# The start of a two-layer transformer kernel: roots, high copies, query spread and filler matmuls rearranged

## The chip, the cores and the metric

One Trainium2 chip with two dies of four cores; the kernel runs on all 8 cores at once. Every core has TensorE (PE, with its weight loads PEld), VectorE (DVE), ScalarE (ACT), GpSimd (POOL) and SyncE (SP), which issues most DMAs. The metric is the device time of one execution in microseconds (us), that of the slowest core.

## The reference

```python
xn = _layernorm(x)                                   # x: (2, 1024, 128)
# attention: 16 heads of 8, with biases and rotation
q, k, v = proj(wq, bq), proj(wk, bk), proj(wv, bv)
q = q * cos + rotate_half(q) * sin;  k = k * cos + rotate_half(k) * sin
attn = softmax(q @ k.T / sqrt(8));   a = (attn @ v) @ wo.T + bo
# second layer on the same xn: 8 heads of 128, 8 experts per head
gate_v, gate_o = top2_gates(sel_v_w), top2_gates(sel_o_w)   # sigmoid, top 2, normalised
v2 = einsum('bshep,bshe->bhsp', xn @ v_w, gate_v)
ctx = softmax(q2 @ k2.T / sqrt(128)) @ v2
out = x + a + einsum('bshep,hepd->bsd', ctx * gate_o, o_w)
```

## The kernel before

Each core takes one of the two sequences of 1024 tokens and a quarter of its queries: 8 token tiles of 128, of which the core's own queries are the first two. All matrices are float32. Products that need the accuracy are made of a high part (fp32r) and a low part.

The work has four stages.

- **Start.** SyncE loads x in two halves and the weights `w_in_s`. VectorE finds mean and variance per half (L1021 to L1030), ScalarE the square root (`find_roots`, L477), VectorE makes `xn` (L1036). PE transposes it (`turn_tokens`, L713), ScalarE copies it to `xt` (`move_tokens`, L483), and PE projects keys and queries onto banks that already hold the bias (`put_bias` L693, `project_keys` L722) and values and gate logits (`project_values` L732, items "I"). PE fills its waits with transposes of the identity into a bank that nobody reads (`keep_warm`, L688). VectorE rotates queries and keys (L1053 to L1081); ScalarE writes their high parts into padded slots of 32 (`round_queries`, `round_keys`, L470 to L507), VectorE the low parts (L1088, L1096); PE transposes the slots (L747, L758), and ScalarE copies keys to `k_t` (L510) and spreads queries into `q_t` (L451, L459), whose other rows GpSimd has zeroed.
- **First maxima.** The 16 heads go in 4 groups. For every group, 8 score products (items "X", L824) are reduced by VectorE to a maximum per query (L1164), which is transposed (`turn_rows`, L831) and written by ScalarE as one more row of `q_t` (`put_rows`, L573). The list `BEFORE` puts the 8 products of group 0 and 2 of group 1 before the first beat, and the other items between them.
- **Beats.** 32 beats (4 groups by 8 key tiles). A beat has 4 score matmuls in two banks (L983), two exponentials on ScalarE (L627), 8 records of head products (L968), and what the table `BESIDE` puts beside it: one maxima product, a key or query piece ("K", "G", "Q"), and from beat 17 on the second layer's first head. VectorE computes the expert gates in 13 parts beside the first beats (`gate_part`).
- **Second layer.** Eight steps, one per head, with value products, scores, context and outputs (L809 to L811, L912); the result is stored at the end.

Every engine runs its list in program order. `BEFORE`, `BESIDE` and `FRONT` are lists written by hand; a fill number `ST_AT` follows from them, and the single banks `st_at` (three of them) are taken in that order: PE waits for ScalarE to have freed the fill three before. The double banks `d_at` (two pairs) are freed by VectorE in the same way.

Of the kernel before, what the change touches and what calls it, by code (L numbers as in the profile page):

```python
# [10 lines left out]
F32 = mybir.dt.float32  # L11
# [40 lines left out]
WARM = 24  # L52
# [3 lines left out]
EARLY, LATE, GATE_PACE = 17, 20, 1.15  # L56

# [8 lines left out]
def first_layer_fillers():  # L66
# [4 lines left out]
    before = maxima[:per + LEAD]  # L71
    between = [("I", 4), ("I", 6), ("K", 1, 0), ("K", 1, 1), ("F", 0), ("F", 1), ("Q", 0), ("K", 2, 0), ("Q", 1), ("K", 2, 1)]
    for n, item in enumerate(between):
        before.insert(1 + 2 * n, item)
# [13 lines left out]
    for b, item in ((2, ("G", 3)), (5, ("K", 3, 0)), (8, ("K", 3, 1)), (11, ("Q", 2)), (14, ("Q", 3))):  # L88
        beside[b].append(item)
# [4 lines left out]
FRONT = [("I", 0), ("I", 2), ("G", 0), ("K", 0, 0), ("K", 0, 1)]  # L94
# [27 lines left out]
def number_fills():  # L122
# [4 lines left out]
    def count(item):  # L127
        if item[0] in "XBVMNOCD":
            d[item] = len(d)
        if item[0] in "IGKFQSAT":  # L130
            st[item] = len(st)
# [5 lines left out]
    st["rows", 0] = len(st)  # L137
# [26 lines left out]
def build(nc, x, w_in, wo_t, b_in, turns, rest_in, wqk, wv, wo, out):  # L164
# [6 lines left out]
    def sem(name):  # L171
# [37 lines left out]
    b_in_s, one_row = sb(front, "b_in_s", [P, 2 * P]), sb(front, "one_row", [P, P])  # L209
    eps_s, quarter = sb(front, "eps_s", [P, 1]), sb(front, "quarter", [P, NT])  # L210
# [5 lines left out]
                       + 2 * NT * HD1 + NT * 12 + 1)  # L216
# [54 lines left out]
    b_loaded, root_ready = sem("b_loaded"), sem("root_ready")  # L271
    xs_hi_made, x_split, ones_put = sem("xs_hi_made"), sem("x_split"), sem("ones_put")
# [46 lines left out]
    def _(pool):  # L319
# [12 lines left out]
        pool.memset(one_row[0:1, :], 1.0).then_inc(bias_put, 1)  # L332
# [10 lines left out]
        pool.memset(m_pad[:, :, :], 0.0).then_inc(blanks_made, 1)  # L343
# [21 lines left out]
        pool.memset(xs_lo[0:1, :].bitcast(F32), 0.0).then_inc(x_split, 1)  # L365

# [71 lines left out]
    def _(act):  # L438

        act.dma_start(b_in_s[0:1, :], b_in.rearrange("(a n) -> a n", a=1)).then_inc(b_loaded, 16)  # L440
# [13 lines left out]
        def spread_wide():  # L454

            act.wait_ge(q_turned_wide, 1)
            for j in range(GH):
# [4 lines left out]
        def halves(buf, off, tiles):  # L462
            return buf[:, tiles, :, 1 + off * HD1:1 + (off + 1) * HD1]

        def round_queries():
# [3 lines left out]
                q = tok[:, 0:NQ, QRY:QRY + P].rearrange("p t (h e) -> p t h e", e=HD1)  # L469
                act.activation(halves(qs, 0, slice(0, NQ)).bitcast(F32R), q, ACT.Copy).then_inc(q_hi_made, 1)  # L470
                act.activation(halves(qs, 2, slice(0, NQ)).bitcast(F32R), q, ACT.Copy).then_inc(q_hi_made, 1)
# [22 lines left out]
        for k in range(2):  # L494
            find_roots(k)
            move_tokens(k)
        move_projected(0)
        round_queries()
        move_projected(2)

        def round_keys(c):
# [3 lines left out]
            k = tok[:, ts, KEY:KEY + P].rearrange("p t (h e) -> p t h e", e=HD1)  # L505
            act.activation(halves(ks, 0, ts).bitcast(F32R), k, ACT.Copy).then_inc(k_hi_made, 1)
            act.activation(halves(ks, 1, ts).bitcast(F32R), k, ACT.Copy).then_inc(k_hi_made, 1)  # L507
# [30 lines left out]

        def round_tokens(part):

            if part == 0:
                act.activation(x_hi[:, :], xt[:, :], ACT.Copy).then_inc(x_hi_made, 1)
            elif part == 1:
                act.activation(xs_hi[:, :], xt[:, :], ACT.Copy).then_inc(xs_hi_made, 1)
            else:
                act.wait_ge(xs_hi_made, 1)
                act.activation(xs_hi[0:1, :], ident[0:1, 0:1].broadcast_to([1, S]), ACT.Copy).then_inc(ones_put, 1)
# [21 lines left out]
        def put_rows(g):  # L569

            bank = drain(("rows", g))
            for j in range(GH):
                ins = act.activation(q_t[j * SLOT:j * SLOT + 1, g, j, :], bank[j * SLOT:j * SLOT + 1, 0:QS], ACT.Copy)  # L573
                if j == GH - 1:
                    ins.then_inc(st_freed, 1)
# [42 lines left out]
        for n, item in enumerate(BEFORE):  # L618
            beside([item])
            if item == ("K", 2, 0):  # L620
                find_chances()
        put_rows(0)
        for b in range(BEATS):
# [8 lines left out]
            if 1 <= b <= 3:  # L632
                round_tokens(b - 1)
# [41 lines left out]
    def _(pe):  # L675
        pe.wait_ge(ident_made, 1)
# [28 lines left out]
        pe.wait_ge(bias_put, 1)  # L705
# [45 lines left out]
        def turn_keys(g, k):  # L751
            if g == 0:

                pe.wait_ge(k_hi_made, 2 * k + 2)
# [7 lines left out]
        keep_warm(6)  # L762
        pe.wait_ge(q_hi_made, 2)
# [571 lines left out]
```

## Time and profile before

| what | us |
|---|---|
| median of 3 runs (lowest to highest) | 283.88 (283.87 to 283.9) |
| the profiled execution | 283.61 |
| its span on the slowest core (all 8: 280.3 to 281.8) | 281.8 |
| busy: PE, PEld | 264.4, 204.0 |
| busy: DVE, ACT, POOL | 213.6, 160.2, 162.9 |

The span runs from the first to the last instruction of the core; the profiled execution's own time has some 1.8 us around it. The busy shares are means over stages that have different limits, so each stage is read by itself.

### The profile page before, as it was taken

The page shows a single profiled execution, that of the slowest core. Times are in us where ns is not written, and L with a number is a line of the kernel's source. Part 1 is how long each engine was busy: PE and PEld are TensorE (multiplying, and loading weights), DVE is VectorE, ACT ScalarE, POOL GpSimd, SP SyncE. Part 2 cuts the span into 40 slices and gives each one's busy share as a digit, 9 for nine tenths or more (in the row PEclk, how much of TensorE's full clock was granted, in tenths as well). Part 3 has the DMA queues.
Part 4 walks back from the last instruction along what each step waited for, and adds up shares of the span by engine and source line. Part 5 has one row for each costly group of instructions (what it writes and reads, how often), then busy time and mean ns, then how long its engine had stood idle before and what let it go on. Part 6 is the DMA issues. An engine that isn't in the chain of part 4 may idle for free.

```text
span 281.8 us, 4473 instructions; the slowest of 8 cores (280.3 to 281.8 us)
## 1 busy us (share of the span) xinstructions
PE 264.4 (94%) x1492; PEld 204.0 (72%) x1492; DVE 213.6 (76%) x613; ACT 160.2 (57%) x394; POOL 162.9 (58%) x116
## 2 busy tenths in 40 slices
PE   7978958999998999999999999999999999999882
PEld 7666844565565656888888888888888888888771
DVE  4686939999674537757987987988888888888476
ACT  2187679877959863744653653653653563551700
POOL 3285009330800751398597687777868859549770
PEclk9799979999999999999999999999999999999998
DMA  5610000020000100222112012022022002002000
GB/s 121 171 73 2 1 0 2 0 77 0 0 2 0 65 13 0 79 73 74 37 41 74 6 73 74 3 74 74 0 76 77 0 1 77 1 0 74 2 0 19
DMA packets 3480, 10.84 MB, mean 38 GB/s; under 512 B 385, under 2 KB 898, under 8 KB 3330
## 3 DMA queue, kind: packets, MB, share of 16 engines
q1 hardware_dynamic: 3312, 10.49, 12.3%
q8 instruction: 12, 0.20, 0.3%
q14 instruction: 10, 0.08, 0.1%
q10 hardware_dynamic: 146, 0.07, 0.1%
HBM read 10.43 MB, written 0.13 MB: 37 GB/s over the span
## 4 chain that ended last, share of the span: by engine, by line
PE 80%; ACT 8%; POOL 4%; issue 4%; DMA 1%; DVE 1%; POOLq 0%; DVEq 0%; ACTq 0%
PE psum L809 14%; PE psum L811 14%; PE psum L810 14%; PE psum L912 7%; PE psum L983 7%; PE psum L968 6%; PE psum L824 5%; PE psum L873 2%; PE psum L688 2%; ACT q_t L573 2%; POOL p_sum L416 2%; DMA raw_o<-in_wo 1%; DVE acc L1189 1%; PE psum L722 1%; ACT prob L627 1%
## 5 line engine op out<-in xcount | busy, mean ns | idle before, releaser
L587 ACT ACTIVATE prod<-psum,gates 128x128 f32<-128x128 f32 x192 | 54.6, 371 | 47.5 <-PE psum L811 47.5
L1189 DVE SCALAR_TENSOR_TENSOR v_f<-psum,gates,v_f 128x128 f32<-128x128 f32 x256 | 69.6, 343 | 6.5 <-PE psum L811 6.5
L809 PE MATMUL psum<-wv_hi,x_hi 128*128 128x512 f32 x128 | 57.0, 445 | 1.1 <-ACT q_t L573 1.1
L811 PE MATMUL psum<-wv_lo,x_hi 128*128 128x512 f32 x128 | 50.5, 394 | 0.0
L810 PE MATMUL psum<-wv_hi,x_lo 128*128 128x512 f32 x128 | 50.3, 393 | 0.0
L1164 DVE TENSOR_REDUCE max_pad<-psum 128x1 f32<-128x1024 f32 x32 | 38.4, 1217 | 11.5 <-PE psum L824 11.2
L627 ACT ACTIVATE prob<-psum 128x512 f32<-128x512 f32 x64 | 34.5, 596 | 14.0 <-PE psum L983 13.6
L1187 DVE TENSOR_SCALAR v_f<-psum,gates 128x128 f32<-128x128 f32 x64 | 19.5, 347 | 26.4 <-PE psum L811 26.3
L369 POOL TENSOR_TENSOR wv_lo<-raw_v,wv_hi 128x1024 fp32r<-128x1024 f32 x8 | 19.2, 2396 | 31.0 <-ACT wv_hi L553 21.7
L399 POOL TENSOR_TENSOR part<-prod 128x768 f32<-128x768 f32 x16 | 29.5, 1841 | 10.9 <-ACT prod L587 10.9
L1189 DVE SCALAR_TENSOR_TENSOR acc<-psum,go,acc 128x128 f32<-128x128 f32 x128 | 34.5, 343 | 1.5 <-PE psum L811 0.7
L912 PE MATMUL psum<-prob,v_f 128*128 128x256 f32 x128 | 32.5, 379 | 0.0
L416 POOL TENSOR_TENSOR p_sum<-prob 128x1024 f32<-128x1024 f32 x8 | 19.1, 2384 | 22.5 <-ACT prob L649 16.9
L983 PEld LDWEIGHTS psum<-q_t,k_t 128*128 128x128 f32 x128 | 18.5, 197 | 17.5 <-ACT prob L627 7.0
L983 PE MATMUL psum<-q_t,k_t 128*128 128x256 f32 x128 | 26.1, 320 | 4.7 <-ACT q_t L573 3.5
L809 PEld LDWEIGHTS psum<-wv_hi,x_hi 128*128 128x128 f32 x128 | 24.1, 188 | 8.1 <-DVE go L1228 2.1
L649 ACT ACTIVATE prob<-psum 128x512 f32<-128x512 f32 x32 | 19.2, 608 | 18.3 <-PE psum L811 18.1
L811 PEld LDWEIGHTS psum<-wv_lo,x_hi 128*128 128x128 f32 x128 | 24.0, 188 | 5.6
L810 PEld LDWEIGHTS psum<-wv_hi,x_lo 128*128 128x128 f32 x128 | 24.1, 189 | 4.0
L912 PEld LDWEIGHTS psum<-prob,v_f 128*128 128x128 f32 x128 | 23.7, 189 | 3.8
L824 PE MATMUL psum<-k_t,q_t 128*128 128x512 f32 x64 | 22.1, 428 | 0.7 <-ACT k_t L510 0.7
L1216 DVE TENSOR_REDUCE m_pad<-psum 128x1 f32<-128x1024 f32 x16 | 19.5, 1219 | 3.6 <-PE psum L873 3.6
(154 smaller groups left out, 471.1 us busy)
## 6 DMA issues: line engine op xcount, KB each, us to landing
raw_v<-in_wv SPq DMA_DIRECT2D x8, 512.0 KB, 4.1
raw_o<-in_wo SPq DMA_DIRECT2D x8, 512.0 KB, 4.0
wqk_s<-in_wqk SPq DMA_DIRECT2D x1, 1024.0 KB, 7.8
x_all<-in_x SPq DMA_DIRECT2D x2, 256.0 KB, 4.0
w_in_s<-in_w_in SPq DMA_DIRECT2D x1, 256.0 KB, 5.3
out<-acc SPq DMA_DIRECT2D x1, 128.0 KB, 1.7
rest_s<-in_rest_in SPq DMA_DIRECT2D x1, 69.0 KB, 3.1
turns_s<-in_turns ACTq DMA_DIRECT2D x1, 64.0 KB, 5.1
```

The lines of the kernel that those rows point to most:

```text
L399: ins = pool.tensor_tensor(part2[:, :, :, :], prod[:, ts, 0:2, :], prod[:, ts, 2:4, :], ALU.add)
L416: ins = pool.tensor_tensor(p_sum[:, :], prob[:, slots[0], :], prob[:, slots[1], :], ALU.add)
L587: ins = act.activation(prod[:, t, e, :], bank[:, e * P:(e + 1) * P], ACT.Copy, scale=gates[:, col:col + 1])
L627: act.activation(prob[:, b % PROBS, k * HALF:(k + 1) * HALF], drain(("beat", b, k)), ACT.Exp, scale=SCALE1).then_inc(st_freed, 1)
L809: pe.matmul(bank, l_hi, r_hi, start=True, stop=False)
L810: pe.matmul(bank, l_lo, r_hi, start=False, stop=False)
L811: return pe.matmul(bank, l_hi, r_lo, start=False, stop=True)
L824: ins = pe.matmul(bank[:, cols], q_t[:, g, j, t * P:(t + 1) * P], k_t[:, g, cols], start=True, stop=True)
L912: ins = pe.matmul(pv[:, 0:QS], v_f[s % 2][:, t, :], prob[:, (2 * s + k // 2) % PROBS, at:at + QS], start=t == 0, stop=t == NT - 1)
L983: ins = pe.matmul(bank[:, c * QS:(c + 1) * QS], k_t[:, g, t * P:(t + 1) * P], q_t[:, g, 2 * k + c, :], start=True, stop=True)
L1164: ins = dve.tensor_reduce(max_pad[:, g, t, j, 0:1], d_at(n), AX_X, ALU.max)
L1189: ins = dve.scalar_tensor_tensor(out=outs[side], in0=src, scalar=g, in1=outs[side], op0=ALU.mult, op1=ALU.add)
```

## The change

The change rewrites the order of the first 40 us and a few instructions in it.

- ScalarE finds both square roots before it copies the first tokens. A one-column exponential (`primed`) after that copy loads the table for exponentials there.
- The two high copies of queries, and the two of each half of the keys, are made by one instruction that reads its source twice. Rotated queries and keys stay where they are made, instead of going to `tok`.
- VectorE instead of ScalarE spreads the queries of group 0 (4 copies of 32 partitions), and writes 2 of the 4 rows of maxima of group 0. ScalarE's spread of groups 1 and 2 moves behind the fourth maxima product ("W").
- All four value projections, the first row turn and the gate exponentials stand among the first maxima. K(2,0), K(2,1), Q(0) and Q(1) move from there into beats 0, 1, 4 and 7.
- The rounding of `xt` to `x_hi` and `xs_hi` moves from beats 1 and 2 to the start; the row of ones is set by GpSimd.
- PE's fillers are matmuls of zeros (`m_pad`, zeroed by VectorE) instead of transposes of the identity, in other numbers and places. The bias products use all 128 rows (127 of them zero) instead of one.

```diff
-    before = maxima[:per + LEAD]
+    before = [maxima[0], ("I", 0), maxima[1], ("I", 2), maxima[2], ("I", 4), maxima[3], ("I", 6), ("W",), maxima[4],
+              ("K", 1, 0), maxima[5], ("K", 1, 1), maxima[6], maxima[7], ("F", 0), ("rows", 0), maxima[8],
+              maxima[9], ("F", 1)]
-    for b, item in ((2, ("G", 3)), (5, ("K", 3, 0)), (8, ("K", 3, 1)), (11, ("Q", 2)), (14, ("Q", 3))):
+    for b, item in ((0, ("K", 2, 0)), (1, ("K", 2, 1)), (2, ("G", 3)), (4, ("Q", 0)), (5, ("K", 3, 0)), (7, ("Q", 1)), (8, ("K", 3, 1)), (11, ("Q", 2)), (14, ("Q", 3))):
-FRONT = [("I", 0), ("I", 2), ("G", 0), ("K", 0, 0), ("K", 0, 1)]
+FRONT = [("K", 0, 0), ("K", 0, 1)]
...
-        pool.memset(m_pad[:, :, :], 0.0).then_inc(blanks_made, 1)
+        act.wait_ge(bias_put, 1)
...
+        def both_high(buf, tiles, at):
+            pair = buf[:, tiles, :, 1 + at * HD1:1 + (at + 2) * HD1]
+            return pair.rearrange("p t h (a e) -> p (t h) a e", a=2).bitcast(F32R)
...
-                act.activation(halves(qs, 0, slice(0, NQ)).bitcast(F32R), q, ACT.Copy).then_inc(q_hi_made, 1)
-                act.activation(halves(qs, 2, slice(0, NQ)).bitcast(F32R), q, ACT.Copy).then_inc(q_hi_made, 1)
+                act.activation(both_high(qs, slice(0, NQ), 1), q, ACT.Copy).then_inc(q_hi_made, 1)
...
-        for k in range(2):
-            find_roots(k)
-            move_tokens(k)
-        move_projected(0)
+        find_roots(0)
+        find_roots(1)
+        move_tokens(0)
+        act.activation(primed[:, :], eps_s[:, :], ACT.Exp)
+        move_tokens(1)
-        move_projected(2)
...
-            act.activation(halves(ks, 0, ts).bitcast(F32R), k, ACT.Copy).then_inc(k_hi_made, 1)
-            act.activation(halves(ks, 1, ts).bitcast(F32R), k, ACT.Copy).then_inc(k_hi_made, 1)
+            act.activation(both_high(ks, ts, 0), k, ACT.Copy).then_inc(k_hi_made, 1)
...
-        round_keys(0)
-        act.wait_ge(zeros_made, 1)
-        spread(0, drain(("G", 0))).then_inc(st_freed, 1)
-        round_keys(1)
+        for c in range(2):
+            round_keys(c)
+            if c == 0:
+                round_tokens(0)
-        spread_wide()
...
-                act.activation(xs_hi[0:1, :], ident[0:1, 0:1].broadcast_to([1, S]), ACT.Copy).then_inc(ones_put, 1)
+        pool.memset(xs_hi[0:1, :].bitcast(F32), 1.0).then_inc(ones_put, 1)
-            for j in range(GH):
+            for j in range(GH if g else GH // 2):
...
-            if item == ("K", 2, 0):
+            if item == ("I", NT - 2):
                 find_chances()
-        put_rows(0)
+            if item == ("K", 1, 1):
+                round_tokens(1)
+            if item[0] == "rows":
+                put_rows(0)
+            if item[0] == "W":
+                spread_wide()
...
-                pe.transpose(place[:, 0:P], ident[:, :], ident[:, :])
+                pe.matmul(place[:, 0:P], m_pad[:, 0, :], m_pad[:, 0, :], start=True, stop=True)
-            row = b_in_s[0:1, KEY:width].rearrange("p (a n) -> p a n", a=1).broadcast_to([1, copies, width])
-            pe.matmul(bank[:, 0:copies * width], one_row[0:1, :], row, start=True, stop=False)
+            row = b_in_s[:, KEY:width].rearrange("p (a n) -> p a n", a=1).broadcast_to([P, copies, width])
+            pe.matmul(bank[:, 0:copies * width], one_row[:, :], row, start=True, stop=False)
...
-        put_bias(keys_at[1], NT // 2, QRY)
+        keep_warm(WARM_MORE)
         turn_tokens(0)
-        keep_warm(4)
+        put_bias(keys_at[1], NT // 2, QRY)
         project_keys(0)
+        keep_warm(2)
         turn_tokens(1)
-        project_values(0)
+        keep_warm(4, tokens_at[0])
         project_keys(1)
-        project_values(2)
+        keep_warm(10)
...
-        keep_warm(6)
-        turn_queries(0, fill(("G", 0))).then_inc(st_filled, 1)
+        turn_queries(0, tokens_at[0]).then_inc(q_turned_first, 1)
...
-        keep_warm(6, tokens_at[0])
+        keep_warm(3, st_at(2))
...
+                if g == 0:
+                    pe.wait_ge(rows_shared, 1)
...
+        dve.memset(m_pad[:, :, :], 0.0).then_inc(pad_made, 1)
+        dve.memset(b_in_s[:, :], 0.0).then_inc(bias_put, 1)
+        then(dve.memset(one_row[:, :], 0.0))
+        dve.memset(one_row[0:1, :], 1.0).then_inc(bias_put, 1)
...
-        dve.tensor_tensor(q4, qa, qb, ALU.add).then_inc(q_rotated, 1)
+        dve.tensor_tensor(qa, qa, qb, ALU.add).then_inc(q_rotated, 1)
-            dve.tensor_tensor(heads(keys[:, ts, :]), heads(turn_a[:, ts, :]), heads(turn_b[:, ts, :]),
+            dve.tensor_tensor(turn_a[:, ts, :], turn_a[:, ts, :], turn_b[:, ts, :], ALU.add).then_inc(k_rotated, 1)
...
+        dve.wait_ge(q_turned_first, 1)
+        for j in range(GH):
+            rows = slice(j * SLOT, (j + 1) * SLOT)
+            ins = dve.tensor_copy(q_t[rows, 0, j, :], tokens_at[0][rows, 0:QS])
+        ins.then_inc(q_spread_first, 1)
...
+            for j in range(GH // 2, GH):
+                row = slice(j * SLOT, j * SLOT + 1)
+                ins = dve.tensor_copy(q_t[row, 0, j, :], st_at(n)[row, 0:QS])
+            ins.then_inc(rows_shared, 1)
```

In the rows below "L" numbers are those of each kernel, so the same instruction has another number in the changed one. The first place is PE from its start to the turn of the queries. Before:

```order
L688 MATMUL psum<-ident 128x128 x24
L693 MATMUL psum<-b_in_s,one_row 128x512
L693 MATMUL psum<-b_in_s,one_row 128x256
L693 MATMUL psum<-b_in_s,one_row 128x512
L713 MATMUL psum<-ident,xn 128x128 x4
L688 MATMUL psum<-ident 128x128 x4
L722 MATMUL psum<-w_in_s,xt 128x256 x2
L722 MATMUL psum<-w_in_s,xt 128x128 x2
L713 MATMUL psum<-ident,xn 128x128 x4
L732 MATMUL psum<-w_in_s,xt 128x256 x2
L722 MATMUL psum<-w_in_s,xt 128x128 x4
L732 MATMUL psum<-w_in_s,xt 128x192 x2
```

PE at the same place, after the change:

```order
L692 MATMUL psum<-m_pad 128x128 x14
L697 MATMUL psum<-b_in_s,one_row 128x512
L697 MATMUL psum<-b_in_s,one_row 128x256
L692 MATMUL psum<-m_pad 128x128 x6
L718 MATMUL psum<-ident,xn 128x128 x4
L697 MATMUL psum<-b_in_s,one_row 128x512
L727 MATMUL psum<-w_in_s,xt 128x256 x2
L727 MATMUL psum<-w_in_s,xt 128x128 x2
L692 MATMUL psum<-m_pad 128x128 x2
L718 MATMUL psum<-ident,xn 128x128 x4
L692 MATMUL psum<-m_pad 128x128 x4
L727 MATMUL psum<-w_in_s,xt 128x128 x4
```

Six fillers now stand ahead of the first transposes, the third bias product behind them, and the value projections (L732 before) are gone from this place.

The second place is ScalarE from the first root to the copy of the first keys. Before:

```order
L477 ACTIVATE root<-mv,eps_s 128x4
L483 ACTIVATE xt<-psum 128x512
L477 ACTIVATE root<-mv,eps_s 128x4
L483 ACTIVATE xt<-psum 128x512
L489 ACTIVATE tok<-psum 128x2x256
L470 ACTIVATE qs<-tok 128x32x8
L471 ACTIVATE qs<-tok 128x32x8
L489 ACTIVATE tok<-psum 128x2x192
L506 ACTIVATE ks<-tok 128x64x8
L507 ACTIVATE ks<-tok 128x64x8
L451 ACTIVATE q_t<-psum 32x256 x4
```

ScalarE at the same place, after the change, down to the copy of the keys:

```order
L483 ACTIVATE root<-mv,eps_s 128x4 x2
L489 ACTIVATE xt<-psum 128x512
L503 ACT_TABLE_LOAD
L503 ACTIVATE primed<-eps_s 128x1
L489 ACTIVATE xt<-psum 128x512
L477 ACTIVATE qs<-q_turned 128x32x16
L520 ACTIVATE ks<-xn 128x64x16
L511 ACTIVATE x_hi<-xt 128x1024
L520 ACTIVATE ks<-xn 128x64x16
L523 ACTIVATE k_t<-psum 128x512 x2
```

The second root stands ahead of the first copy, the spread (L451 before) is gone, and the table load and `x_hi` are new here.

The third place is PE from the last two maxima products before the first row turn on. Before:

```order
L824 MATMUL psum<-k_t,q_t 128x512 x2
L786 MATMUL psum<-xt,form_s 128x256 x2
L824 MATMUL psum<-k_t,q_t 128x512 x2
L758 MATMUL psum<-ident,ks 128x128 x4
L831 MATMUL psum<-ident,max_pad 128x128 x2
L983 MATMUL psum<-q_t,k_t 128x256 x4
L824 MATMUL psum<-k_t,q_t 128x512 x2
L983 MATMUL psum<-q_t,k_t 128x256 x4
```

PE there, after the change:

```order
L783 MATMUL psum<-k_centred,wqk_s 128x128 x4
L838 MATMUL psum<-ident,max_pad 128x128 x2
L831 MATMUL psum<-k_t,q_t 128x512 x4
L783 MATMUL psum<-k_centred,wqk_s 128x128 x4
L992 MATMUL psum<-q_t,k_t 128x256 x4
L831 MATMUL psum<-k_t,q_t 128x512 x2
L764 MATMUL psum<-ident,ks 128x128 x4
L992 MATMUL psum<-q_t,k_t 128x256 x4
```

The row turn (L831 before, L838 after) now stands ahead of the ninth and tenth maxima products, and the key transposes (L764) beside the first beat.

## Rows read from the trace of the kernel before

**Rows 1.** Page, 40 slices of the span: granted clock in tenths.

```profile
PEclk9799979999999999999999999999999999999998
```

**Rows 2.** Chain of waits, first 42 us: start, length in us, what.

```profile
6.91 2.55 PE psum L693 x6
...
10.09 0.60 ACT xt L483
...
10.74 2.93 PE psum L722 x8
...
15.26 0.98 PE psum L722 x8
...
22.87 0.70 PE psum L824 x2
...
24.22 0.46 PE psum L824 x2
...
25.79 0.44 PE psum L758 x4
...
27.96 0.89 PE psum L778 x8
...
30.66 0.88 PE psum L786 x4
...
33.16 1.28 ACT L534
```

**Rows 3.** Timeline, PE fillers: start, length, line, what, count; core 5.

```profile
1.53 5.38 PE L688 MATMUL psum<-ident 128*128 128x128 f32 x24 [1.53 <-POOL ident L330]
...
16.73 0.82 PE L688 MATMUL psum<-ident 128*128 128x128 f32 x6
```

**Rows 4.** The same fillers, first part, on core 2.

```profile
1.53 4.45 PE L688 MATMUL psum<-ident 128*128 128x128 f32 x24 [1.53 <-POOL ident L330]
```

**Rows 5.** Windows, core 5: window, length, busy PE PEld DVE ACT POOL, PEclk, DMA, GB/s.

```profile
10.00:11.00 1.00, 0.75 (x6) 0.52 (x5) 0.03 (x1) 0.78 (x2) 0.00 (x0) 0.86 0.99 262
...
14.00:15.00 1.00, 1.00 (x7) 0.81 (x5) 1.00 (x5) 0.57 (x1) 1.00 (x1) 0.93 0.86 341
...
34.00:38.00 4.00, 0.90 (x8) 0.58 (x5) 1.53 (x2) 3.95 (x10) 0.00 (x0) 1.00 0.00 0
38.00:42.00 4.00, 3.82 (x20) 3.03 (x20) 1.70 (x3) 2.49 (x6) 0.00 (x0) 0.57 0.00 0
```

**Rows 6.** Timeline of VectorE and ScalarE, first 23 us; idle before it in brackets.

```profile
10.97 0.18 DVE L1032 RECIPROCAL rstd<-root 128x4 f32<-128x4 f32 x1 [2.19 <-ACT root L477]
...
11.43 1.11 DVE L1036 TENSOR_SCALAR xn<-x_all,mv,rstd 128x128 f32<-128x128 f32 x4
...
12.92 0.42 DVE L1053 TENSOR_TENSOR q_turned<-psum,turns_s 128x256 f32<-128x256 f32 x1 [0.38 <-PE psum L722]
...
16.30 0.42 DVE L1096 TENSOR_TENSOR qs<-tok,qs 128x256 fp32r<-128x256 f32 x1
...
18.21 0.69 DVE L1081 TENSOR_TENSOR tok<-xn,turn_b 128x512 f32<-128x512 f32 x1
18.45 1.51 ACT L451 ACTIVATE q_t<-psum 32x256 fp32r<-32x256 f32 x4
...
19.99 0.70 ACT L506 ACTIVATE ks<-tok 128x512 fp32r<-128x512 f32 x1
```

**Rows 7.** Timeline around the first maxima and the first beat.

```profile
23.68 6.90 DVE L1164 TENSOR_REDUCE max_pad<-psum 128x1 f32<-128x1024 f32 x6 [2.26 <-PE psum L824]
...
36.62 1.51 ACT L573 ACTIVATE q_t<-psum 1x256 fp32r<-1x256 f32 x4
...
38.18 1.22 PE L983 MATMUL psum<-q_t,k_t 128*128 128x256 f32 x4 [3.29 <-ACT q_t L573]
...
40.30 1.23 DVE L1164 TENSOR_REDUCE max_pad<-psum 128x1 f32<-128x1024 f32 x1 [4.77 <-PE psum L824]
...
41.70 1.06 ACT L542 ACTIVATE x_hi<-xt 128x1024 fp32r<-128x1024 f32 x1
```

**Rows 8.** Windows, beats 0 to 8.

```profile
38.20:55.30 17.10, 15.81 (x113) 9.74 (x113) 14.89 (x16) 14.41 (x28) 8.57 (x4) 0.91 0.00 1
```

**Rows 9.** Timeline, PE, score matmuls of two successive beats.

```profile
65.69 0.74 PE L983 MATMUL psum<-q_t,k_t 128*128 128x256 f32 x4
...
67.40 0.74 PE L983 MATMUL psum<-q_t,k_t 128*128 128x256 f32 x4
```

More of the change, by code:

```diff
@@ L50 @@
 LEAD = 2
-WARM = 24
+WARM, WARM_MORE = 14, 6
 ROWS_BEAT = NT - 2
 EARLY, LATE, GATE_PACE = 17, 20, 1.15
+GATE_SKIP, GATE_AHEAD = 99, 0
 def second_layer_order(h):
@@ L70, in first_layer_fillers @@
     per = NQ * GH
-    before = maxima[:per + LEAD]
-    between = [("I", 4), ("I", 6), ("K", 1, 0), ("K", 1, 1), ("F", 0), ("F", 1), ("Q", 0), ("K", 2, 0), ("Q", 1), ("K", 2, 1)]
-    for n, item in enumerate(between):
-        before.insert(1 + 2 * n, item)
+    before = [maxima[0], ("I", 0), maxima[1], ("I", 2), maxima[2], ("I", 4), maxima[3], ("I", 6), ("W",), maxima[4],
+              ("K", 1, 0), maxima[5], ("K", 1, 1), maxima[6], maxima[7], ("F", 0), ("rows", 0), maxima[8],
+              maxima[9], ("F", 1)]
     rest = maxima[per + LEAD:]
@@ L129, in count @@
             d[item] = len(d)
-        if item[0] in "IGKFQSAT":
+        if item[0] in "IGKFQSAT" or item[0] == "rows":
             st[item] = len(st)
@@ L136, in number_fills @@
         count(item)
-    st["rows", 0] = len(st)
     for b in range(BEATS):
@@ L493, in _, with round_tokens @@
         act.wait_ge(root_ready, 1)
-        for k in range(2):
-            find_roots(k)
-            move_tokens(k)
-        move_projected(0)
-        round_queries()
-        move_projected(2)
+        find_roots(0)
[3 more added lines that the diff above has]
+        move_tokens(1)
+        round_queries()
+        def round_tokens(part):
+            if part == 0:
+                act.wait_ge(x_moved, 2)
+                act.activation(x_hi[:, :], xt[:, :], ACT.Copy).then_inc(x_hi_made, 1)
+            else:
+                act.activation(xs_hi[:, :], xt[:, :], ACT.Copy).then_inc(xs_hi_made, 1)
         def round_keys(c):
@@ L537, in find_chances @@
                            scale=-1.0).then_inc(ex_made, 1)
[L539 to L546, printed above, removed]
-                act.activation(xs_hi[0:1, :], ident[0:1, 0:1].broadcast_to([1, S]), ACT.Copy).then_inc(ones_put, 1)
         def round_early(h, k):
@@ L616, in beside @@
                     move_queries(item[1])
-        for n, item in enumerate(BEFORE):
+        for item in BEFORE:
             beside([item])
-            if item == ("K", 2, 0):
+            if item == ("I", NT - 2):
                 find_chances()
-        put_rows(0)
+            if item == ("K", 1, 1):
[4 more added lines that the diff above has]
+                spread_wide()
         for b in range(BEATS):
@@ L959, in _ @@
                 "S": scores, "R": context, "N": turn_sums, "O": outputs, "C": turn_first, "D": project_first,
-                "K": turn_keys, "F": make_forms, "Q": project, "G": spread_queries, "I": project_values}
+                "K": turn_keys, "F": make_forms, "Q": project, "G": spread_queries, "I": project_values, "rows": turn_rows}
         def head_products(b):
@@ L972, in _ @@
         for item in BEFORE:
-            work[item[0]](*item[1:])
-        turn_rows(0)
+            if item[0] != "W":
+                work[item[0]](*item[1:])
         for b in range(BEATS):
@@ L1047, in table @@
                 [P, tiles.stop - tiles.start, NH1, hi - lo])
-        keys, queries = tok[:, :, KEY:KEY + P], tok[:, 0:NQ, QRY:QRY + P]
         def turn(source, by_cos, by_sin, tiles):
@@ L1069, in turn_keys @@
             turn(projected(t), heads(turn_a[:, ts, :]), heads(turn_b[:, ts, :]), ts).then_inc(k_read, 1)
-        q4 = heads(queries)
         qa, qb = heads(q_turned[:, 0, :].rearrange("p (t n) -> p t n", n=P)), heads(q_turned[:, 1, :].rearrange("p (t n) -> p t n", n=P))
@@ L1262, in beside, with share_rows @@
                     work[item[0]](*item[1:])
+        def share_rows():
+            n = ST_AT["rows", 0]
+            dve.wait_ge(st_filled, n + 1)
+            for j in range(GH // 2, GH):
+                row = slice(j * SLOT, j * SLOT + 1)
+                ins = dve.tensor_copy(q_t[row, 0, j, :], st_at(n)[row, 0:QS])
+            ins.then_inc(rows_shared, 1)
         part = 0
-        for item in BEFORE:
+        shared = BEFORE.index(("rows", 0))
+        for n, item in enumerate(BEFORE):
             if item[0] == "X":
                 key_maxima(*item[1:])
+            if n == shared:
+                share_rows()
+            if item[0] == "X" and n > shared + GATE_SKIP:
+                gate_part(part)
+                part += 1
         for b in range(BEATS):
             beside(BESIDE[b])
-            while part < GATE_PARTS and int(part * GATE_PACE) <= b:
+            while part < GATE_PARTS and int((part - GATE_AHEAD) * GATE_PACE) <= b:
                 gate_part(part)
```

42 lines of the change are left out of this document (22 added, 20 removed).

## The prediction

> **What bounds the kernel now.** I read the page first: the granted clock is full in most slices and at 7 tenths in two, the second slice of 7 us and the sixth [rows 1]. The chain of waits then says what sets the time. After 38 us it is nearly all PE, and nothing there has a fixed time of its own: every load and every item waits for a step before it. So what comes earlier at 38 us should come earlier at the end. I therefore cut the first part at three moments of core 5: T = 12.92, VectorE's first work on the projected queries [rows 6]; M = 22.87, the first maxima product [rows 2]; B = 38.18, the first beat [rows 7]. The rest, from B to the profiled execution's own time of 283.61, is 245.43 us.
>
> Up to T PE is last: fillers to 6.91, bias products for 2.55, then the first projections, which take 2.93 us for 768 columns where the second ones take 0.98 for 512 [rows 2]. That is the clock: from 10.7 to 14.1 us it is at 1.2 GHz (the means of 0.86 and 0.93 are the two ends of that stretch) [rows 5]. Before it fell PE had run the bias products, which use one of 128 rows, and eight transposes. It falls again at 38, after four microseconds in which PE was busy for 0.90 [rows 5]. From T to M VectorE and ScalarE pass queries and keys to and fro, with a spread of 1.51 us on ScalarE in the middle [rows 6]. From M to B VectorE reduces at 1.15 us each (6.90 for 6) [rows 7], then ScalarE is last with a table load of 1.28 us [rows 2], the gate exponentials, three copies and four rows (1.51 us); PE waits 3.29 us for it [rows 7].
>
> **Start to T.** The second root no longer stands behind the first copy, so VectorE doesn't wait 2.19 us for it, and the second half of `xn`, done at 12.54, is done at about 10.35 [rows 6]. That isn't last: PE comes later. PE can start when `m_pad` is zeroed instead of at 1.53; not before 0.7, I take 1.0. A matmul of 128 columns that is no transpose leaves two records (the 4 instructions of the first projections are 8 records), so 14 fillers are 28 records. At 1.2 GHz a record takes (6.91 - 1.53)/24 = 0.224 us [rows 2, 3]: 6.3, to 7.3. The bias columns ahead of the transposes are 768 of 1280: 2.55 x 0.6 = 1.5, to 8.8. Six more fillers, 12 records at the higher clock (half of 0.224), 1.3: to 10.1. Four transposes 0.45 and the third bias product 1.0 bring 11.6, while ScalarE's copy of 0.60 ends near 11.4. The first 512 columns now take 0.98 instead of two thirds of 2.93: T = 12.6. So the many fillers pay back most of what the clock gives; the gain up to here is 0.3. The four VectorE memsets end before x arrives, and the bias load starts some 0.5 later but is used only at 7.3.
>
> **T to M, 9.95 before.** VectorE's order stays: low part of the queries at T + 3.4 (16.30), second addition at T + 5.3 (18.21), done at T + 6.0 [rows 6]. ScalarE's high copies of half of the keys are one instruction of 1024 elements, for which I take the 1.06 of `x_hi` [rows 7] against two of 0.70; bounds 0.9 and 1.4. It does the first half to T + 4.6, `x_hi` to T + 5.6, and is free when the second half comes at T + 6.0; it is done at 7.1. VectorE's last low part ends at 7.8. The last key transposes (0.6) and the copy (0.60) give T + 9.1. Beside them VectorE spreads the queries, 4 casts of 256 columns: 0.34 to 0.42 each by its own 256-column work [rows 6], 1.5 in sum, T + 9.3. PE's ten fillers (20 records, 2.2 us) end at T + 5.6 and the query turns at T + 6.4, just ahead of the first keys at T + 6.6, so they cost nothing at 2.4 GHz; at 1.2 GHz they would cost about 2. M = 12.6 + 9.3 = 21.9, against 22.87.
>
> **M to B, 15.31 before.** First reduction at M + 0.8, eight at 1.15: M + 10.0. The row turn stands directly behind: 0.4. Then PE has two maxima products (0.46 each), the second forms (0.89) [rows 2] and 0.2 of handshakes: M + 12.4. VectorE's two rows and ScalarE's two (0.75) end near 11.2 and 11.9, ahead of that. ScalarE has from M + 1.4 on four value copies (2.1), exponentials (0.9), the wide spread (2.4), two key copies, `xs_hi`, one form (2.9 in sum): 9.7, so it is free for the rows within 0.7 of their arrival. The table load goes to a place where ScalarE waits for PE's second transposes. GpSimd gets the tokens' split early. B = 21.9 + 12.4 = 34.3, that is 3.9 earlier.
>
> **From B on.** Beats 0 to 8 took 17.1 us, with VectorE busy for 14.9, ScalarE for 14.4 [rows 8]. PE's own pace is 1.71 a beat (65.69 to 67.40) [rows 9]; eight are 13.7, and the old items bring 0.9. The four moved items are 2 x 0.44 + 2 x 0.88 = 2.6 on PE [rows 2], so PE alone now needs 17.2. ScalarE gets 3.4 (two copies of 0.6, four of 0.55) and loses 3.2 (`x_hi`, `xs_hi`, the ones). In return the clock is full: the gap of 3.29 ahead of B is mostly gone. I take 17.4, 0.3 more than before; bounds 16.5 and 19.7. From beat 8 on the work is the same.
>
> Sum: 34.3 + 245.4 + 0.3 = 280.0 on the profile's footing. The median of the runs, 283.88, is 0.27 above the profiled execution, so I predict 280.3. Less than 0.2% (0.57 us) can't be told from no change.
>
> **A rule against the trace.** The fillers on core 5 were transposes, and its clock rose all the same: in the core 2 trace the 24 fillers took 4.45 us where core 5 needed 5.38, so the clock there rose amid transposes alone [rows 3, 4]. The Trainium skill (TensorE: Matmul & The Clock Gate, part 4 on transposes) says that transposes don't count as activity for the clock. The trace disagrees. By that rule matmuls of zeros would raise the clock sooner than transposes did, and the time would be that of the first rival.
>
> **Rivals.**
> 1. *The clock rises during the first fillers on every core.* The fillers start 0.5 us earlier and are full matmuls. With the rise at about 4, 13 records run at 0.224 and 15 at 0.112: 1.7 to 5.6, T = 10.9, just above the floor that `xn` sets. All else stays: 1.7 less, 278.6. For it: core 2 rose there [rows 4]. Against: core 5 didn't, and the slowest core counts, and each core has its own moment.
> 2. *The beats take it back.* PE, ScalarE and VectorE are each near 85 to 100% of beats 0 to 8, so the 2.6 us of moved PE work may come on top instead of into gaps: 17.1 + 2.6 = 19.7, 282.6. For it: VectorE is busy for 14.9 of 17.1 with maxima and gates. Against: PE's busy time there was stretched by the low clock.
> 3. *Slower: zeros don't hold the clock.* If matmuls of zeros leave the clock at 1.2 GHz from the start to M, the six fillers cost 1.3 more, the bias products 2.6, the projections 2, and the 2, 4, 10 and 3 fillers behind T another 2 to 4: M comes near 31, B at 43, the end at 289. It decides from the point at which the start loses more than 3.6, about the price of three quarters of that. Against: the identity is zero in 127 of 128 places, and the clock rose on it.
> 4. *Nothing to measure:* a new wait in one place (the spread on VectorE, the shared rows) of some 3.5 us. Nothing on the lists is that long.
>
> **How the numbers follow.** Forecast 0.52, rival 1 0.25, rival 2 0.14, rival 3 0.04, rival 4 0.05, shared between no change (0.03) and a little slower (0.01) or faster. Faster 0.92, same 0.03, slower 0.05. The range reaches from a bit below rival 1 (T to M may be 0.6 better by the bounds) to rival 2: 278.0 to 282.6. The forecast's own range is 279.3 to 281.3.
>
> **What would show it.** Right: a granted clock of 1.00 in the windows 10 to 14 and 34 to 42 on the slowest core; T near 12.6, M near 21.9, B near 34.3; beats 0 to 8 in 17 to 18; ScalarE's table load with a wait of PE behind it. T near 11 is rival 1. T right and beats near 19.7 is rival 2. A clock of 0.50 around 8 to 12 us is rival 3. The prediction is wrong if B comes early and the end doesn't, for then something after B has a time of its own.

## The result, and the profile after

The changed kernel takes 279.76 us (279.42 to 279.94, four runs) against 283.88 (283.87 to 283.9): a ratio of 0.9854, 95% interval 0.9837 to 0.9871, so 4.1 us faster. The profiled execution took 279.90, its span on the slowest core is 278.1 (all eight: 276.0 to 278.1). Three single executions of the experiments below, at 296, 308 and 308 us, ran with cores of one die at a lower granted clock, and the medians and ranges given there are without them.

The page's row of the granted clock, which answers to [rows 1]:

```profile
PEclk9999999999999999999999999999999999999999
```

Both dips, in the second slice and in the sixth, are gone. The row does not show the level before the first bias product: it reads 9 in the first slice of both kernels, while the 28 records of fillers of the changed kernel there take 6.28 us, 0.224 each, and the twelve behind them 1.34, 0.112 each. Up to about 7 us the level is therefore read from the length of the records. The chain of waits of the slowest core, now core 2, over its first 45 us (start, length in us, what) answers to [rows 2, 6 and 7]:

```profile
1.20 6.28 PE psum L692 x28
7.48 1.29 PE psum L697 x4
8.78 1.34 PE psum L692 x12
10.11 0.44 PE psum L718 x4
10.55 0.86 PE psum L697 x2
11.41 0.97 PE psum L727 x4
...
12.47 0.42 DVE q_turned L1065
...
15.93 0.34 DVE qs L1106
...
17.76 0.70 DVE xn L1092
...
18.49 1.14 ACT ks L520
...
19.68 0.57 issue
20.26 0.40 DVE q_t L1118
...
22.02 0.73 PE psum L831 x2
...
24.12 8.02 DVE max_pad L1181 x7
...
32.19 0.44 PE psum L838 x2
32.62 0.92 PE psum L831 x4
33.54 0.89 PE psum L783 x8
34.43 0.47 PE psum L992 x4
```

The reader is to see four links. PE's fillers and bias products (L692, L697) are the whole path up to the first projections; VectorE's first work on the queries starts at 12.47, which is T. From there the path is VectorE's, through one high copy of ScalarE and VectorE's own low part behind it, to the four casts that spread the queries, and M is 22.02. (The 0.57 that the chain lists as issue is that low part, as the timeline below shows.) Then seven reductions in a row, the row turn, and PE's own work up to the first beat: B is 34.19 (34.43 in the chain, where the last maxima product still overlaps). The end of the stretch from T to M in VectorE's timeline:

```profile
19.65 0.69 DVE L1098 TENSOR_TENSOR ks<-xn,ks 128x512 fp32r<-128x512 f32 x1 [0.59 <-ACT ks L520]
20.26 1.71 DVE L1118 CAST q_t<-psum 32x256 fp32r<-32x256 f32 x4
```

The windows of the same core (window, length, busy time of PE, PEld, DVE, ACT, POOL, granted clock, DMA share, GB/s) answer to [rows 5 and 8]:

```profile
10.00:14.00 4.00, 4.00 (x29) 3.24 (x27) 2.17 (x8) 2.35 (x4) 3.27 (x1) 1.00 0.86 205
...
18.00:22.00 4.00, 2.34 (x18) 1.74 (x16) 3.34 (x7) 2.35 (x4) 1.57 (x1) 1.00 0.00 0
...
28.00:32.00 4.00, 3.15 (x18) 2.14 (x16) 4.00 (x4) 3.94 (x9) 4.00 (x4) 1.00 0.00 0
32.00:36.00 4.00, 3.81 (x26) 3.38 (x26) 3.42 (x6) 3.32 (x7) 3.68 (x3) 1.00 0.00 0
...
34.19:51.79 17.60, 16.83 (x131) 10.72 (x130) 16.34 (x18) 15.51 (x32) 1.55 (x2) 1.00 0.01 1
```

PE is busy for most of every window, least from 18 to 22, and the clock is at 2.4 GHz in every window shown. On all eight cores PE's longest wait between 10 and 60 us is 0.91, ahead of the first maxima product. Beats 0 to 8 take 17.60 with VectorE busy for 16.34. The moments side by side, each on its slowest core, where the last column is the start of the last head product, the end of the beats:

| kernel | T | M | B | last head product |
|---|---|---|---|---|
| before | 12.92 | 22.87 | 38.18 | 112.47 |
| after | 12.47 | 22.02 | 34.19 | 108.75 |

The end of the beats moved by 3.72 and the profiled execution by 3.71 (283.61 to 279.90): what is won ahead of the second layer passes through it untouched.

### The profile page after: what moved, and what is told of

Same layout as the page of the kernel before. It is cut to its first block, busy times and chain, and to the rows that moved or that the text cites. A ratio compares the mean times of both kernels' runs of the same rounds, so it can differ in the third digit from the quotient of the medians.

```text
span 278.1 us, 4551 instructions; the slowest of 8 cores (276.0 to 278.1 us)
## 1 busy us (share of the span) xinstructions
PE 265.5 (95%) x1530; PEld 206.2 (74%) x1530; DVE 216.4 (78%) x623; ACT 157.5 (57%) x385; POOL 162.9 (59%) x115
## 4 chain that ended last, share of the span: by engine, by line
PE 79%; DVE 7%; POOL 4%; issue 3%; ACT 3%; DMA 1%; POOLq 0%; DVEq 0%; ACTq 0%
PE psum L814 15%; PE psum L816 14%; PE psum L815 14%; PE psum L919 7%; PE psum L992 7%; PE psum L975 6%; PE psum L831 4%; DVE max_pad L1181 3%; PE psum L692 3%; PE psum L880 3%; POOL p_sum L419 2%; DVE acc L1206 1%; DMA raw_o<-in_wo 1%; ACT q_t L575 1%; PE psum L791 1%
## 5 line engine op out<-in xcount | busy, mean ns | idle before, releaser
L633 ACT ACTIVATE prob<-psum 128x512 f32<-128x512 f32 x64 | 34.7, 598 | 12.5 <-PE psum L992 12.0
L402 POOL TENSOR_TENSOR part<-prod 128x768 f32<-128x768 f32 x16 | 29.5, 1844 | 10.8 <-ACT prod L588 10.8
L992 PEld LDWEIGHTS psum<-q_t,k_t 128*128 128x128 f32 x128 | 17.4, 188 | 11.9 <-ACT prob L633 5.6
L992 PE MATMUL psum<-q_t,k_t 128*128 128x256 f32 x128 | 24.5, 310 | 0.1
L831 PE MATMUL psum<-k_t,q_t 128*128 128x512 f32 x64 | 21.4, 417 | 1.3 <-DVE q_t L1118 0.9
```

The costliest lines, as they stand in the source:

```text
L402: ins = pool.tensor_tensor(part2[:, :, :, :], prod[:, ts, 0:2, :], prod[:, ts, 2:4, :], ALU.add)
L633: act.activation(prob[:, b % PROBS, k * HALF:(k + 1) * HALF], drain(("beat", b, k)), ACT.Exp, scale=SCALE1).then_inc(st_freed, 1)
L831: ins = pe.matmul(bank[:, cols], q_t[:, g, j, t * P:(t + 1) * P], k_t[:, g, cols], start=True, stop=True)
L992: ins = pe.matmul(bank[:, c * QS:(c + 1) * QS], k_t[:, g, t * P:(t + 1) * P], q_t[:, g, 2 * k + c, :], start=True, stop=True)
```

## Experiments

There are three groups: the start and the kind of the fillers; the early load, the items, the spread and the copies; the roundings and the faster versions. The kernel before, run on the same chip beside each group, had medians of 283.86, 283.67 and 284.02.

### The start alone: roots, clock, and both

Three versions of the kernel before. Roots only:

```diff
-        for k in range(2):
-            find_roots(k)
-            move_tokens(k)
+        find_roots(0)
+        find_roots(1)
+        for k in range(2):
+            move_tokens(k)
```

Clock only (with `m_pad`, `b_in_s` and `one_row` zeroed by VectorE as in the changed kernel):

```diff
-            for _ in range(count):
-                pe.transpose(place[:, 0:P], ident[:, :], ident[:, :])
+            for _ in range(count // 2):
+                pe.matmul(place[:, 0:P], m_pad[:, 0, :], m_pad[:, 0, :], start=True, stop=True)
...
-            pe.matmul(bank[:, 0:copies * width], one_row[0:1, :], row, start=True, stop=False)
+            pe.matmul(bank[:, 0:copies * width], one_row[:, :], row, start=True, stop=False)
```

Expected of the roots alone:

> The kernel before, with one edit: ScalarE finds both roots ahead of the first copy of tokens. My theory: in the kernel before, VectorE waits 2.19 us for the second root, but its first work on the queries starts at 12.92, when PE has projected them, and PE is the later of the two. So the second half of xn comes at about 10.4 and nothing follows: 283.6 to 283.9, no change. Rival: the root is on the path, and up to 2 us are gained (281.7 to 282.8).

Of the clock edits alone:

> The kernel before, with only the edits for TensorE's clock: 12 matmuls of zeros for the 24 transposes (and half as many at the other places), bias products over all 128 rows. My theory: the clock stays at 2.4 GHz from 10.7 to 14.1 us, the projections take 1.5 instead of 2.9, but VectorE can't start on the queries before it has made the second half of xn at 12.5, since the second root still stands behind the first copy. Gain of 0.3 to 0.9: 283.0 to 283.6. Rival: the clock was all that held the start, gain 1.3 to 1.6 (282.3 to 282.6).

And of both together:

> The kernel before with both of these edits, roots and clock. My theory: each takes away what is last once the other is done, so together they bring more than the sum of the two: the first work on the queries near 11.5 instead of 12.9, gain 1.2 to 1.6, 282.3 to 282.7. Rival: the gains add (283.2 or so).

Measured: 283.81 for the roots (interval of the ratio 0.999 to 1.001), 284.58 for the clock edits (1.0013 to 1.0034, slower), 283.94 for both (0.999 to 1.002). The first agrees with the time that my theory gave, but not by its reason. In that trace T came between 11.8 and 12.4 and B as early as 36.4, and yet the beats ended at 111.3 to 113.0, as before (111.8 to 112.7). On core 1, with B at 36.37, the clock averages 0.72 from 34 to 46 us, against 0.86 on core 5 of the kernel before. The second and third fell outside both theories. With the clock edits alone T came at 10.8 to 12.1, but five of the eight cores were at 0.50 from 20 to 24 us, fell again ahead of 42, and ended the beats at 113.3 to 113.6. The cores of the third run say why. Their spans and mean granted clocks in one and the same execution of the kernel with both edits:

```profile
core 0: 277.7 us, clock 0.998
core 1: 279.0 us, clock 0.993
...
core 5: 282.0 us, clock 0.981
```

Windows of core 0, then of core 1 and of core 5, with the columns as above:

```profile
20.00:24.00 4.00, 3.27 (x19) 2.85 (x18) 2.41 (x3) 3.70 (x7) 1.39 (x2) 1.00 0.02 4
...
36.00:42.00 6.00, 5.90 (x46) 3.93 (x50) 4.65 (x6) 5.36 (x12) 2.28 (x1) 1.00 0.01 3
```

```profile
20.00:24.00 4.00, 4.00 (x24) 3.46 (x24) 3.31 (x3) 3.49 (x7) 1.39 (x2) 1.00 0.02 4
...
36.00:42.00 6.00, 6.00 (x37) 3.73 (x36) 5.02 (x6) 4.95 (x11) 2.90 (x2) 0.72 0.00 0
```

```profile
20.00:24.00 4.00, 3.30 (x9) 2.95 (x10) 1.22 (x1) 3.32 (x6) 0.76 (x1) 0.50 0.01 4
...
36.00:42.00 6.00, 3.75 (x20) 2.33 (x20) 2.40 (x3) 5.28 (x11) 0.00 (x0) 0.77 0.00 0
```

Core 0, once at 2.4 GHz, kept it and ended at 277.7. Core 1 went down to 1.2 GHz around 36 to 40, as five others did, and core 5 there and in the whole window 20 to 24. So with one program and one order, no fall, one and two falls end at 277.7, 279.0 and 282.0. The start was won (T between 10.6 and 11.5 on all eight), and the slowest core gave it back. What PE of core 5 did ahead of the first of its two falls is in its timeline (start, length, line, what, idle time before it in brackets):

```profile
17.66 0.63 PE L760 MATMUL psum<-ident,ks 128*128 128x128 f32 x4 [1.94 <-issue]
...
20.70 1.19 PE L826 MATMUL psum<-k_t,q_t 128*128 128x512 f32 x2 [0.73 <-ACT k_t L511]
```

and ahead of the second:

```profile
38.25 0.74 PE L985 MATMUL psum<-q_t,k_t 128*128 128x256 f32 x4 [3.29 <-ACT q_t L574]
```

PE stood idle for 1.94 us ahead of the key transposes and for 3.29 ahead of the first beat, waiting for the rows of maxima. The first maxima product took 1.19 where it takes 0.73 in the changed kernel. But core 0 has the same two waits (1.94 at 18.20, 3.30 at 36.10) and no fall. So such a wait lets the clock fall on some cores of an execution and not on others, and it is the slowest core that counts. In the changed order neither wait is left (0.91 is the longest), and none of its eight cores falls: ten fillers stand ahead of the queries' transposes, and value projections and the row turn between the maxima. Which of these moves is needed was not tried one by one.

Core 0 also separates the clock from the order. From T to the last head product it needs 97.7 us (11.52 to 109.19) in the old order without a fall; the kernel before needs 99.6 on core 5, and the changed kernel 96.3 on each of its eight cores. Of the 3.3 that the changed kernel wins behind T, 1.9 are falls of the clock that are gone and 1.4 is the order itself.

### The kind of the fillers

The changed kernel with transposes (two for each matmul, so the records are as many) and one row of bias:

```diff
-            for _ in range(count):
-                pe.matmul(place[:, 0:P], m_pad[:, 0, :], m_pad[:, 0, :], start=True, stop=True)
+            for _ in range(2 * count):
+                pe.transpose(place[:, 0:P], ident[:, :], ident[:, :])
...
-            pe.matmul(bank[:, 0:copies * width], one_row[:, :], row, start=True, stop=False)
+            pe.matmul(bank[:, 0:copies * width], one_row[0:1, :], row, start=True, stop=False)
```

> The changed kernel with the kinds of its fillers and bias products put back (transposes of the identity, two for each matmul, so that as many records are left; one row of bias), all else as changed. My theory: the clock falls after the one-row products as it did in the kernel before, for some 3.4 us of the start, and the ten fillers and the projections take double: 1.5 to 3.5 slower than the changed kernel, 281.3 to 283.3. Rival: the six more fillers hold the clock whatever their kind, 279.7 to 280.2.

Measured: 280.43 (280.40 to 280.79), between the two, 0.7 above the changed kernel. My theory falls: no window of any core between 8 and 46 us shows a clock below 1.00. PE's start in its profile (core 7):

```profile
1.54 6.00 PE L692 MATMUL psum<-ident 128*128 128x128 f32 x28 [1.54 <-POOL ident L333]
7.47 1.55 PE L697 MATMUL psum<-b_in_s,one_row 1*128 1x512 f32 x4
8.95 1.53 PE L692 MATMUL psum<-ident 128*128 128x128 f32 x12
...
11.90 1.57 PE L727 MATMUL psum<-w_in_s,xt 128*128 128x256 f32 x8
```

It starts at 1.54 instead of 1.20, since it must wait for GpSimd's identity, and its latest T is 13.2 instead of 12.5. So here the number and place of the fillers hold the clock, whatever their kind. The whole 0.7 stands ahead of T, for from T to the last head product both kernels need 96.3. The first fillers end 0.2 later (7.47 to 7.53 against 7.32, the start of the bias products on the slowest cores). The larger part, 0.5, is behind them: from the first bias product to the first projection it is 4.43 (7.47 to 11.90) against 3.93 in the chain above (7.48 to 11.41), and the edit changes the bias products in that stretch to one row.

### Parts of the changed kernel, one at a time

The early table load:

```diff
-        act.activation(primed[:, :], eps_s[:, :], ACT.Exp)
```

> The changed kernel without the early exponential, so that the table for exponentials is loaded ahead of the gate exponentials, among the first maxima. My theory: in the trace of the changed kernel ScalarE works without a gap from 27.5 us until it writes its two rows of maxima at 33.1 to 33.8, and the first beat starts at 34.2 behind other PE work; 1.28 us more in that queue move the rows by 1.28 and the first beat by about 1.0: 280.3 to 281.0. Rival: the load hides in ScalarE's gaps there (it waits for every value projection), 279.5 to 280.0.

Measured: 280.33 (279.90 to 280.66), 0.6 later, at the lower edge of my theory. The traces show it without the scatter of T: from T to the last head product every core needs 97.0 instead of 96.3. In the timeline of core 7 the load stands in ScalarE's full stretch, and the two rows (L574) come at 34.28 instead of 33.06:

```profile
27.46 1.28 ACT L545 ACT_TABLE_LOAD   x1
...
34.28 0.74 ACT L574 ACTIVATE q_t<-psum 1x256 fp32r<-1x256 f32 x2
```

The four moved items (they leave the table `BESIDE` as well):

```diff
-              maxima[9], ("F", 1)]
+              maxima[9], ("F", 1), ("Q", 0), ("K", 2, 0), ("Q", 1), ("K", 2, 1)]
...
+            if item == ("K", 2, 0):
+                pe.wait_ge(rows_shared, 1)
```

> The changed kernel with Q(0), K(2,0), Q(1) and K(2,1) back ahead of the first beat (behind the second forms; they stood between the maxima products before) instead of in beats 0, 1, 4 and 7. My theory: ahead of the first beat nothing hides them, so that beat starts 2.6 to 3.2 us later, and beats 0 to 8 take 1.5 to 2.2 less: 0.6 to 1.5 slower than the changed kernel, 280.3 to 281.3. Rival: the beats took back as much as the items cost, and the two are equal (279.5 to 280.0).

Measured: 279.65 (279.49 to 280.04), no difference. The rival holds: on core 1, whose T of 12.53 is that of the slowest cores there, the first beat starts at 37.13, 2.9 later than in the changed kernel, and the last head product at 108.77, the same. From B to that product it is 71.6 against 74.6 (108.75 - 34.19).

The spread back on ScalarE (VectorE's four casts are taken out):

```diff
+        act.wait_ge(zeros_made, 1)
+        act.wait_ge(q_turned_first, 1)
+        spread(0, tokens_at[0]).then_inc(q_spread_first, 1)
         for k in range(2):
             move_keys(0, k)
```

> The changed kernel with the spread of group 0's queries on ScalarE again (4 copies of 32 partitions, 1.5 us, behind its second copy of the keys' high part). My theory: VectorE's four casts took 1.71 us and are last before the first maxima product; ScalarE's take 1.5 but stand ahead of both key copies, so the keys become last: 0.2 to 0.5 later, 280.0 to 280.4. Rival: it is this move that makes the stretch before the first maxima shorter, then 1.0 to 1.5 is lost (280.8 to 281.3).

Measured: 279.67 (279.52 to 279.76), no difference. M comes at 22.25 instead of 22.02, and from T to M it is 9.76 on every core instead of 9.55. That is the lower edge of my theory, and the time doesn't tell it. The high copies as two instructions (the keys' are shown, the queries' are changed alike):

```diff
-            act.activation(both_high(ks, ts, 0), k, ACT.Copy).then_inc(k_hi_made, 1)
+            for a in range(2):
+                ins = act.activation(both_high(ks, ts, 0)[:, :, a:a + 1, :], k[:, :, 0:1, :], ACT.Copy)
+            ins.then_inc(k_hi_made, 1)
```

> The changed kernel with the two high copies as two instructions each (queries, and both halves of the keys). My theory: 1.13 us for one instruction of 1024 elements against 1.25 for two of 512, and only the second half of the keys is last: 0.1 later, not to be told from the changed kernel, 279.6 to 280.1. Rival: each instruction has a fixed cost that counts three times, 0.5 to 0.8 later (280.3 to 280.6).

Measured: 279.95 (279.69 to 280.15), 0.2 later, which the two spreads of runs don't separate; from T to M it is 9.7 on every core, 0.15 more. Neither of these two edits carries the gain.

The roundings of the tokens back in beats 1 and 2 (without the row of ones, which stays on GpSimd; `round_tokens(0)` is taken out of the start as well):

```diff
-            if item == ("K", 1, 1):
-                round_tokens(1)
...
+            if b in (1, 2):
+                round_tokens(b - 1)
```

> The changed kernel with the two roundings of the tokens on ScalarE (x_hi, xs_hi, 2.1 us) back in beats 1 and 2. After the run with the moved items I think that those items are worth nothing, and that the beats gained since ScalarE no longer rounds there (the kernel before had 3.2 us of it in beats 1 to 3) and since the clock doesn't fall at 38 us. My theory: 0.7 to 1.5 slower than the changed kernel, 280.4 to 281.3. Rival: PE and VectorE bound those beats, the rounding hides, 279.5 to 280.0.

Measured: 281.07 (280.75 to 281.55), 1.3 later. My theory holds. Its beats 0 to 8 take 18.95 on core 6 instead of 17.60:

```profile
34.25:53.20 18.95, 17.10 (x131) 10.79 (x129) 18.26 (x18) 17.31 (x34) 7.13 (x4) 1.00 0.01 1
```

ScalarE is busy for 17.31 there against 15.51, and core 2 shows the place: PE waits 1.09 us inside a beat for an exponential that stands behind `xs_hi`:

```profile
43.21 0.50 PE L990 MATMUL psum<-q_t,k_t 128*128 128x256 f32 x2 [1.09 <-ACT prob L629]
```

### Faster than the change

Three versions of the changed kernel: Q(1) and Q(2) in beats 10 and 12 (only the entries around them are shown); 11 and 3 fillers for 14 and 6; both.

```diff
-(7, ("Q", 1)), (8, ("K", 3, 1)), (11, ("Q", 2))
+(8, ("K", 3, 1)), (10, ("Q", 1)), (12, ("Q", 2))
...
-WARM, WARM_MORE = 14, 6
+WARM, WARM_MORE = 11, 3
```

The later items:

> The changed kernel with Q(1) in beat 10 instead of 7 and Q(2) in beat 12 instead of 11. In its trace PE waits 1.18 us at 50.2 ahead of Q(1), for the four rows of maxima that ScalarE writes there (row turn of beat 6). My theory: without an item of a single bank in that beat, most of this wait goes: 0.3 to 0.8 faster, 279.0 to 279.5. Rival: the next beat's score matmuls wait for the same bank instead, no change (279.6 to 280.0).

Fewer fillers:

> The changed kernel with 11 and 3 fillers instead of 14 and 6 ahead of the first transposes. In its trace the first half of xn is done at 7.5 us, but PE turns it only at 10.1 on the slowest core. My theory: PE reaches the transposes 1.2 to 1.9 us earlier, the first work on the queries is then held by the second half of xn at 10.7 and the projections: 0.7 to 1.2 earlier, and the end too: 278.6 to 279.2. Rival: with fewer fillers the clock rises later or falls, and the gain is lost (279.7 to 281).

Both:

> Both of these, fewer fillers and Q(1) later. My theory: they act in different places and add, 278.2 to 278.9. Rival: only one of them counts, 279.0 to 279.6.

Measured: 279.40 (279.30 to 279.51) for the items, 278.53 (278.30 to 278.58) for fewer fillers (ratio to before 0.9811, 0.9786 to 0.9835), 278.53 (278.31 to 278.70) for both. The items bring 0.4, the fillers 1.2, and the time of both together is that of the fillers alone, though within my theory's range. The traces say more. With the items moved, B to the last head product takes 74.3 instead of 74.6 on every core, in the third run too, so they are worth 0.2. The other 0.2 of the first run is its latest T, 12.16 instead of 12.51, and in the third run the latest T is 0.1 later than with fewer fillers alone (11.09 against 10.98). In the fillers' trace the first projections come at 9.46 to 9.74 instead of 11.25 to 11.41 in the changed kernel on its slowest core, here on core 6:

```profile
1.20 4.57 PE L692 MATMUL psum<-m_pad 128*128 128x128 f32 x22 [1.20 <-DVE m_pad L1025]
5.61 1.46 PE L697 MATMUL psum<-b_in_s,one_row 128*128 128x512 f32 x4
6.90 0.83 PE L692 MATMUL psum<-m_pad 128*128 128x128 f32 x6
7.70 0.63 PE L718 MATMUL psum<-ident,xn 128*128 128x128 f32 x4
...
9.61 1.57 PE L727 MATMUL psum<-w_in_s,xt 128*128 128x256 f32 x8 [0.43 <-ACT xt L489]
```

T lies between 10.69 and 10.98 on all eight cores, where the changed kernel had 10.95 to 12.51. On five cores the second half of `xn` holds it now, ending 0.1 to 0.2 ahead of T; on the other three PE still comes last, 0.5 behind it. The two versions with fewer fillers are the fastest of the study, 5.5 below their before.

## Why the prediction was right, and where a step missed

**Start to T.** Forecast 12.6, measured 12.47. The terms came as worked out: 28 records of fillers in 6.28 (6.3), bias columns 1.29 (1.5), twelve records 1.34 (1.3), projections 0.97 (0.98). PE started at 1.20, not at 1.0; the bias products, 0.2 and 0.14 shorter than forecast, make up for it. That the second half of `xn` is early but not last is shown too: it ends at 10.7 on that core.

**T to M.** Forecast 9.3, measured 9.55. The casts began 7.8 behind T, as forecast, right behind VectorE's last low part. The missing 0.25 is in the casts and behind them: they took 1.71 for 1.5, at their upper bound. The step also explained its gain wrongly: it credited ScalarE's single instructions and the spread. With either undone the stretch is longer by only 0.15 and 0.2. What the stretch of 9.95 had lost in the kernel before was the clock, at 1.2 GHz until 14.1 on core 5. Core 2 of the kernel before, whose clock was up again by 12, needs 9.26 (12.10 to 21.36), and the old order takes the same at full clock with the early root (9.26 on core 0 with both edits, 11.52 to 20.78) and without it (9.29 on core 1 with the clock edits alone, 11.78 to 21.07). So the old order at full clock is 0.3 faster here than the new one with its 9.55. Some 0.2 of these are the casts, which end at 21.97, behind the second copy of the keys at 21.75 (ScalarE, 21.15 and 0.60).

**M to B.** Forecast 12.4, measured 12.17, with the row turn, two products and forms in the order of the sum. But 2.9 of the 3.1 that this stretch lost (15.31 to 12.17) are the four items that went into the beats, as the experiment with them shows. The rest nets 0.3, with 0.9 of the table load in it: without the early load M to B takes 13.1.

**From B on.** Forecast 17.4 for beats 0 to 8 and 0.3 more in sum; measured 17.60, and from B to the last head product 74.56 against 74.29, 0.3 more. The sum is right, its terms aren't: I booked ScalarE's 3.4 in and 3.2 out as nearly nothing, and the 2.6 of PE's work as fitting into PE's gaps. By the runs the items cost the beats 2.9 (74.6 against 71.6), the roundings that left gave 1.3, and the clock gave 1.2 (core 0 of the roots and clock run, with the old beats and no fall, needs 109.19 - 36.10 = 73.1 where the kernel before needs 74.3). 73.1 + 2.9 - 1.3 = 74.7. So the second rival's mechanism is real, 2.9 for 2.6 expected, and two others pay for it. That they do so almost to the tenth is luck.

**The whole.** 280.0 on the profile's footing against 279.90 measured. To it I added 0.27, by which the median of before lies above its profiled execution; the median of after lies 0.14 below its own, so 280.3 became 0.5 too high. That distance isn't a property of the kernel and shouldn't have been carried over.

**The rivals.** An early clock came on six cores, not on every one. There the first 28 filler records took 4.76 to 5.99 us and T was 10.95 to 12.18; on cores 2 and 3 they took 6.28 and 6.32, with T at 12.47 and 12.51, and these two set the time. The beats took back the items but not the gain. Zeros do hold the clock. The forecast had the clock as one term beside others; the runs of the start alone show that it decides what an early start is worth. In the kernel before, an early start by itself is worth nothing, since the clock then falls on most cores longer or in another place.

**The rule.** The Trainium skill (TensorE: Matmul & The Clock Gate, part 4) has transposes not counting as activity for the clock. In the run with transposes as fillers the clock rose amid the first of them: on its core 1 the 28 took 5.28 us, where 28 at 0.224 would take 6.3. It then shows a full clock in every window from 8 to 46 us on all cores. So the trace again disagrees.

## What to carry to other kernels

Ask of every early gain whether PE still has work afterwards: a wait behind it (1.9 and 3.3 us here) can cost a stretch at half clock that is worth more than the gain. It does so on some cores and not on others, and the unluckiest of the eight counts. To tell what an edit is worth, compare stretches core by core: here the changed kernel needs 96.3 us from T to the last head product on every core, and only T scatters. Fillers belong where PE would wait, not ahead of work that is already due: six too many at the start cost 1.2 us. And when work is moved out of a critical stretch into beats that are 90% full, count it in full there; what pays is taking out work of the engine that the beats wait for.

## What the hardware showed that I had not expected

- The cores of one execution see the clock change at different moments. In the run with roots and clock, T was within 0.9 us on all cores and the ends 4.3 us apart (277.7 to 282.0).
- The core-dependent part can be made smaller: with fewer fillers the spread of T over the cores shrank from 1.56 us (10.95 to 12.51) to 0.29 (10.69 to 10.98), and in the run with both edits, which has the same start, to 0.77 (10.32 to 11.09).
- A wait of 3.30 us ahead of the first beat left the clock of core 0 at 2.4 GHz, while one of 3.29 on core 5 of the same execution was followed by a fall.
- A cast of 32 partitions by 256 from PSUM takes VectorE 0.43 us (1.71 for four), as long as a tensor-tensor operation on 128 by 256 (0.42); ScalarE does it in 0.38 (1.51 for four).
